# Attention chunks reordered, softmax denominators taken with one product over folded row sums

**Profiler page.** The page is one execution under the profiler, slowest core; times in us unless marked ns, Lnnn a source line. Parts: engine busy times, 40 slices in busy tenths (PEclk is TensorE's granted clock), DMA queues, the critical chain, the costliest instruction groups (busy, mean ns, idle before and its releaser), DMA issues.

```text
span 2910.7 us, 45726 instructions; the slowest of 8 cores (2903.1 to 2910.7 us)
## 1 busy us (share of the span) xinstructions
PE 2844.0 (98%) x14224; PEld 1341.7 (46%) x14224; DVE 1521.5 (52%) x2276; ACT 1054.6 (36%) x1378; POOL 724.7 (25%) x650
## 2 busy tenths in 40 slices
PE   5999999999999999999999999998999999999999
PEld 2554464444444444444444444443444444444444
DVE  6842058677578587687686786785111111111111
ACT  3630045456455465455454554563000000000000
POOL 2000013233233333323333332332222222222221
PEclk9999999999999999999999999999999999999999
DMA  9875112222222222222222222258666665666662
GB/s 293 249 202 153 31 45 80 76 75 83 79 78 72 81 82 71 79 82 75 80 77 81 75 83 76 85 170 251 151 147 147 147 153 145 148 148 147 151 145 80
DMA packets 158218, 339.93 MB, mean 117 GB/s; under 512 B 34976, under 2 KB 71200, under 8 KB 156960
## 3 DMA queue, kind: packets, MB, share of 16 engines
q1 hardware_dynamic: 136352, 316.02, 39.9%
q10 hardware_dynamic: 21632, 20.98, 2.4%
HBM read 261.95 MB, written 54.00 MB: 109 GB/s over the span
## 4 chain that ended last, share of the span: by engine, by line
PE 91%; DMA 4%; DVE 2%; ACT 1%; issue 1%; SPq 0%; POOL 0%; ACTq 0%; DVEq 0%; POOLq 0%
PE P L566 35%; PE S L649 20%; PE P L649 10%; PE S L673 8%; PE C L702 8%; PE P L553 5%; DMA st<-wv 1%; PE S L664 1%; PE S L622 1%; PE S L665 1%; PE C L719 1%; DMA wvst<-wv 1%; PE S L539 1%; DVE sacc L903 1%; PE C L528 1%
## 5 line engine op out<-in xcount | busy, mean ns | idle before, releaser
L566 PE MATMUL P<-big,wb 128*128 128x512 bf16 x5120 | 1328.6, 379 | 0.0
L1045 ACT ACTIVATE pT<-S,sml 128x1024 bf16<-128x1024 f32 (+2 forms) x640 | 630.3, 985 | 564.7 <-PE S L673 558.8
L566 PEld LDWEIGHTS P<-big,wb 128*128 128x128 bf16 x5120 | 490.6, 98 | 535.6 <-issue 1.0
L649 PE MATMUL S<-big,wb 128*128 128x512 bf16 x2688 | 597.3, 379 | 0.0
L903 DVE TENSOR_TENSOR sacc<-sacc,pT 128x1024 f32<-128x1024 f32 x288 | 367.0, 1274 | 199.8 <-ACT pT L1045 197.9
L1091 POOL CAST wb<-st 128x1024 bf16<-128x1024 f32 x156 | 283.9, 1820 | 566.7 <-ACT pT L1045 400.9
L1100 POOL TENSOR_TENSOR pT<-pT,cm 128x256 bf16<-128x256 bf16 x256 | 213.0, 832 | 829.6 <-ACT pT L1045 827.6
L649 PEld LDWEIGHTS S<-big,wb 128*128 128x128 bf16 x2688 | 262.9, 98 | 317.0
L1069 ACT ACTIVATE gs<-C 128x512 f32<-128x512 f32 x128 | 76.3, 597 | 818.6 <-PE C L719 818.6
L1112 POOL TENSOR_TENSOR ob<-ob,xr 128x512 f32<-128x512 f32 x128 | 191.4, 1495 | 719.5 <-DVE ob L926 708.8
L702 PE MATMUL C<-pT,vb 128*128 128x512 bf16 (+3 forms) x1280 | 340.0, 347 | 3.5 <-POOL pT L1103 2.2
(11 more groups left out here) (70 smaller groups left out, 1719.1 us busy)
## 6 DMA issues: line engine op xcount, KB each, us to landing
st<-wq SPq DMA_DIRECT2D x128, 512.0 KB, 4.0
st<-wo SPq DMA_DIRECT2D x128, 512.0 KB, 5.8
xs<-x_tok SPq DMA_DIRECT2D x64, 512.0 KB, 7.1
xr<-xT SPq DMA_DIRECT2D x128, 256.0 KB, 4.7
outT<-ob SPq DMA_DIRECT2D x128, 256.0 KB, 3.5
evs<-ev SPq DMA_DIRECT2D x304, 64.0 KB, 2.0
st<-wk SPq DMA_DIRECT2D x32, 512.0 KB, 4.2
ctxs<-ctst SPq DMA_DIRECT2D x120, 128.0 KB, 2.3
```

Of the source, the lines that this page charges most:

```text
L566: mm = pe.matmul(P[u % 2][:, :], wb[i % 2][:, c * 128:(c + 1) * 128], bigc(tc, c), start=(c == 0), stop=(c == NEC - 1))
L649: mm = pe.matmul(obank(u), wb[SIDX[("o", eb)] % 2][:, c * 128:(c + 1) * 128], bigc(tc, c), start=(c == 0), stop=(c == NEC - 1))
L1045: a.activation(pT[PR[n] % 4][:, e0:e1], S[n % 2][:, e0:e1], AF.Exp, bias=sml[:, C_SH:C_SH + 1], scale=ISQ).then_inc(act_d)
```

**Starting point.**

| what | us |
|---|---|
| time, median of 3 runs | 2914.21 |
| the profiled execution's own time | 2912.2 |
| its span (slowest core, core 2) | 2910.7 |
| spans of the 8 cores | 2903.1 to 2910.7 |
| TensorE matmul busy | 2844.0 (98%) |
| VectorE busy | 1521.5 (52%) |
| ScalarE busy | 1054.6 (36%) |
| GpSimd busy | 724.7 (25%) |

**Reference program.**

```python
xn = layernorm(x)                                  # x: 8 x 2048 x 4096, one batch element per core
q, k, v = xn @ Wq.T, xn @ Wk.T, xn @ Wv.T          # 32 query heads, 8 key/value heads, head size 128
q, k = rope(q), rope(k)
scores = q @ k.T / sqrt(128)                       # causal: the upper triangle is masked
attn = softmax(scores)
s = (attn @ v) @ Wo.T
router = 8 * softmax(xn @ Wr.T + br)               # 8 low-rank experts of rank 16
g = silu(2 * sum_h router_h * (xn @ A_h.T) @ B_h.T)
out = x + s * g
```

**Patch.** The chunks of a head run in the order 1, 2, 0 with 3, the two tiles of chunk 0 standing within chunk 3; a chunk's `C` bank and `sacc` buffer come from a table. D tiles stand five tiles behind the last tile of their chunk. The folded sums are folded once more, from 128 to 64 rows, by a copy and an add on VectorE. ScalarE writes the high bfloat16 part into rows 0 to 63 of one tile `hl`, two tiles after the chunk's last; VectorE writes the low part into rows 64 to 127, three tiles after. One product with ones sums both. The last chunk of all is split on VectorE alone.

```diff
 for _hg in range(NS):
-    TILES += [(_hg, "A", 0, 0), (_hg, "B", 0, 0)]
+    TILES += [(_hg, "A", 1, 0), (_hg, "B", 1, 0), (_hg, "F", 1, 0), (_hg, "F", 1, 1)]
     if _hg:
         TILES += [(_hg - 1, "D", 3, 0)]
-    for _tq in range(1, 4):
-        TILES += [(_hg, "A", _tq, 0), (_hg, "B", _tq, 0), (_hg, "F", _tq, 0), (_hg, "D", _tq - 1, 0)]
-        TILES += [(_hg, "F", _tq, f) for f in range(1, 2 * _tq)]
+    TILES += [(_hg, "A", 2, 0), (_hg, "B", 2, 0), (_hg, "F", 2, 0), (_hg, "F", 2, 1), (_hg, "D", 1, 0)]
+    TILES += [(_hg, "F", 2, 2), (_hg, "F", 2, 3)]
+    TILES += [(_hg, "A", 3, 0), (_hg, "B", 3, 0), (_hg, "F", 3, 0), (_hg, "F", 3, 1), (_hg, "D", 2, 0)]
+    TILES += [(_hg, "A", 0, 0), (_hg, "B", 0, 0), (_hg, "F", 3, 2), (_hg, "F", 3, 3), (_hg, "F", 3, 4)]
+    if _hg < NS - 1:
+        TILES += [(_hg, "F", 3, 5), (_hg, "D", 0, 0)]
+    else:
+        TILES += [(_hg, "D", 0, 0), (_hg, "F", 3, 5)]
 TILES += [(NS - 1, "D", 3, 0)]
+def chunk(hg, tq):
+    return 4 * hg + (2, 0, 1, 3)[tq]
+BANK, BEFORE = {}, {}
+for _hg in range(NS):
+    for _tq in (1, 2, 0, 3):
+        _ck = chunk(_hg, _tq)
+        BANK[_ck] = (_hg + (_tq in (0, 2))) % 2
+        BEFORE[_ck] = max([_c for _c in range(_ck) if BANK[_c] == BANK[_ck]], default=None)
...
@@ TensorE, scores(n), a D tile
                     pe.wait_ge(hl_d, ck + 1)
-                    pe.matmul(S[n % 2][:, 0:512], ones[:], hi[:, :], start=True, stop=False)
-                    pe.matmul(S[n % 2][:, 0:512], ones[:], lo[:, :], start=False, stop=True
+                    pe.matmul(S[n % 2][:, 0:512], ones[:], hl[ck % 2][:, :], start=True, stop=True
                               ).then_inc(sc_mm)
@@ TensorE, product with the values
                     if kd == "A":
-                        if ck >= 2:
-                            pe.wait_ge(cx_d, ck - 1)
+                        if BEFORE[ck] is not None:
+                            pe.wait_ge(cx_d, BEFORE[ck] + 1)
@@ VectorE, at the start of tile n
+                if n - 3 in LAST_OF and LAST_OF[n - 3] < 4 * NS - 1:
+                    ck = LAST_OF[n - 3]
+                    v.wait_ge(h_a, ck + 1)
+                    if ck >= 2:
+                        v.wait_ge(sc_mm, D_AT[ck - 2] + 1)
+                    v.tensor_tensor(hl[ck % 2][64:128, :], sacc[BANK[ck]][0:64, 0:512], hl[ck % 2][0:64, :], ALU.subtract
+                                    ).then_inc(hl_d)
@@ VectorE, after the last tile of a chunk
                         v.tensor_tensor(sa[:, 0:512], sa[:, 0:512], sa[:, 512:1024], ALU.add).then_inc(cb_d)
                         v.wait_ge(cb_d, ck + 1)
-                        if ck:
-                            v.wait_ge(sc_mm, D_AT[ck - 1] + 1)
-                            v.wait_ge(hl_d, ck)
-                        v.tensor_copy(hi[:, :], sa[:, 0:512]).then_inc(h_d)
-                        v.wait_ge(h_d, ck + 1)
-                        v.tensor_tensor(lo[:, :], sa[:, 0:512], hi[:, :], ALU.subtract).then_inc(hl_d)
+                        v.tensor_copy(sa[0:64, 512:1024], sa[64:128, 0:512]).then_inc(mu_d)
+                        v.wait_ge(mu_d, ck + 1)
+                        v.tensor_tensor(sa[0:64, 0:512], sa[0:64, 0:512], sa[0:64, 512:1024], ALU.add).then_inc(fd_d)
...
@@ ScalarE, after the exponential of tile n
+                if n - 2 in LAST_OF and LAST_OF[n - 2] < 4 * NS - 1:
+                    ck = LAST_OF[n - 2]
+                    a.wait_ge(fd_d, ck + 1)
+                    if ck >= 2:
+                        a.wait_ge(sc_mm, D_AT[ck - 2] + 1)
+                    a.copy(hl[ck % 2][0:64, :], sacc[BANK[ck]][0:64, 0:512]).then_inc(h_a)
```

More of the change, by code:

```diff
@@ L144 @@
     if _kd == "D":
-        D_AT[4 * _hg + _tq] = _n
+        D_AT[chunk(_hg, _tq)] = _n
     else:
@@ L148 @@
         _mk += _kd in "AB"
-        LASTP[4 * _hg + _tq] = _n
+        LASTP[chunk(_hg, _tq)] = _n
     MK.append(_mk)
@@ L153 @@
 for _n, (_hg, _kd, _tq, _f) in enumerate(TILES):
-    if _kd == "A" and _tq == 0:
+    if _kd == "A" and _tq == 1:
         H_FIRST[_hg] = _n
@@ L201 @@
 NCB = (NS - 2) // 5
-CTX_TILES = ((6, 8, 10, 12, 14, 16), (17, 19, 21, 23, 25, 27), (29, 31, 33, 35, 37, 39), (41, 42, 43, 44, 45, 46))
+CTX_TILES = ((8, 10, 11, 13, 15, 16), (17, 19, 21, 23, 25, 27), (29, 31, 33, 35, 37, 39), (41, 42, 43, 44, 45, 46))
 CTX_AT = {}
@@ L267, in build_nc @@
         sacc = [at("sacc0", R + 49664, 1024, F32), at("sacc1", ST + 4096, 1024, F32)]
-        hi = at("hi", R + 53760, 512, BF16)
-        lo = at("lo", R + 54784, 512, BF16)
+        hl = [at("hl%d" % i, R + 53760 + 1024 * i, 512, BF16) for i in range(2)]
         rd = at("rd", R + 55808, 512, F32)
@@ L334, in build_nc @@
         pv_mm = sem("pv_mm")
-        sum_d, cb_d, h_d, hl_d = sem("sum_d"), sem("cb_d"), sem("h_d"), sem("hl_d")
+        sum_d, cb_d, hl_d = sem("sum_d"), sem("cb_d"), sem("hl_d")
+        mu_d, fd_d = sem("mu_d"), sem("fd_d")
+        h_a, h_v = sem("h_a"), sem("h_v")
         rd_d, cx_d = sem("rd_d"), sem("cx_d")
@@ L449, in _ @@
                     hg, _, tq, _ = TILES[n - 1]
-                    ck = 4 * hg + tq
+                    ck = chunk(hg, tq)
                     sp.wait_ge(cx_d, ck + 1)
@@ L647, in o_part @@
                 if eb == 0 and c >= NS - 2:
-                    pe.wait_ge(cx_d, 4 * c + tc + 1)
+                    pe.wait_ge(cx_d, chunk(c, tc) + 1)
                 mm = pe.matmul(obank(u), wb[SIDX[("o", eb)] % 2][:, c * 128:(c + 1) * 128], bigc(tc, c),
@@ L656, in scores @@
                 hg, kd, tq, f = TILES[n]
-                h, ck = hg // GQ, 4 * hg + tq
+                h, ck = hg // GQ, chunk(hg, tq)
                 if n < 2:
@@ L689, in _ @@
                     hg, kd, tq, f = TILES[m]
-                    h, ck = hg // GQ, 4 * hg + tq
+                    h, ck = hg // GQ, chunk(hg, tq)
                     if kd == "A":
-                        if ck >= 2:
-                            pe.wait_ge(cx_d, ck - 1)
+                        if BEFORE[ck] is not None:
+                            pe.wait_ge(cx_d, BEFORE[ck] + 1)
                         else:
                             pe.wait_ge(lt_ev, TBL)
-                        if tq == 0 and hg % GQ == 0:
+                        if tq == 1 and hg % GQ == 0:
                             pe.wait_ge(v_ld[h % 2], 16 * (h // 2 + 1))
@@ L701, in _ @@
                     for j, o, w, t0 in parts(kd, tq, f):
-                        mm = pe.matmul(C[ck % 2][:, t0:t0 + w], vb[h % 2][:, j * 128:(j + 1) * 128],
+                        mm = pe.matmul(C[BANK[ck]][:, t0:t0 + w], vb[h % 2][:, j * 128:(j + 1) * 128],
                                        pT[PR[m] % 4][:, o:o + w], start=(j == 4 * tq),
@@ L867, in _ @@
                             v.wait_ge(ct_st[ck % 2], 16 * (ck // 2))
-                        v.tensor_tensor(ctst[ck % 2][:, :], C[ck % 2][:, :], rd[:, :], ALU.mult).then_inc(cx_d)
+                        v.tensor_tensor(ctst[ck % 2][:, :], C[BANK[ck]][:, :], rd[:, :], ALU.mult).then_inc(cx_d)
                     else:
                         v.wait_ge(pj_mm, NU - TCH + tq + 1)
-                        v.tensor_tensor(bigc(tq, hg), C[ck % 2][:, :], rd[:, :], ALU.mult).then_inc(cx_d)
+                        v.tensor_tensor(bigc(tq, hg), C[BANK[ck]][:, :], rd[:, :], ALU.mult).then_inc(cx_d)
                 if n < NT and TILES[n][1] != "D":
                     hg, kd, tq, f = TILES[n]
-                    ck = 4 * hg + tq
-                    sa = sacc[ck % 2]
+                    ck = chunk(hg, tq)
+                    sa = sacc[BANK[ck]]
                     p = pT[PR[n] % 4]
                     if kd == "A" and tq == 0:
-                        if ck >= 2:
-                            v.wait_ge(hl_d, ck - 1)
+                        if BEFORE[ck] is not None:
+                            v.wait_ge(hl_d, BEFORE[ck] + 1)
                         v.memset(sa[:, 0:128], 0.0)
@@ L907, in _ @@
                         v.wait_ge(cb_d, ck + 1)
-                        if ck:
-                            v.wait_ge(sc_mm, D_AT[ck - 1] + 1)
-                            v.wait_ge(hl_d, ck)
-                        v.tensor_copy(hi[:, :], sa[:, 0:512]).then_inc(h_d)
-                        v.wait_ge(h_d, ck + 1)
-                        v.tensor_tensor(lo[:, :], sa[:, 0:512], hi[:, :], ALU.subtract).then_inc(hl_d)
+                        v.tensor_copy(sa[0:64, 512:1024], sa[64:128, 0:512]).then_inc(mu_d)
+                        v.wait_ge(mu_d, ck + 1)
+                        v.tensor_tensor(sa[0:64, 0:512], sa[0:64, 0:512], sa[0:64, 512:1024], ALU.add).then_inc(fd_d)
+                        if ck == 4 * NS - 1:
+                            v.wait_ge(fd_d, ck + 1)
+                            v.wait_ge(sc_mm, D_AT[ck - 2] + 1)
+                            v.tensor_copy(hl[ck % 2][0:64, :], sa[0:64, 0:512]).then_inc(h_v)
+                            v.wait_ge(h_v, 1)
```

(2 more changed lines are left out.)

**Outcome.** The kernel now needs 2.1% more time.

The changed kernel took 2975.41 us (2971.8 to 3030.8, 4 runs) against 2913.3 us before (2911.76 to 2915.74, 4 runs): ratio 1.0213, 95% interval 1.0197 to 1.0228. It is slower by 62 us, where 22 us less had been forecast.

What follows compares the result with a forecast made beforehand. The prediction took TensorE to bound the attention stage, with VectorE just keeping up: 2914.2 us less 27.6 us for removed products plus 5 us for first and last heads and stalls gave 2891 us, range 2880 to 2908 us.

Steps and rivals of the forecast that it cites:

- TensorE as the bound before: Attention stage: TensorE sets the pace, busy 39.93 of 40 us in the late window at granted clock 1.00.
- 27.6 us for 128 products of 0.216 us: Products with ones on TensorE: one of two 512-column products removed per chunk, 0.216 us each, saves 27.6 us.
- The later denominators: Later place of the denominators: can also take the 2.3 us of waits for the low part; nothing counted for it.
- VectorE's net addition of 0.75 us per chunk: VectorE, each chunk: copy and add of 64 x 512 gained, high-part cast lost, about 0.57 + 0.75 - 0.57 us.
- It should just fit: VectorE, heads projecting only queries: work rises from 36 of 43.5 us to 39 of about 42.6 us, and still fits.
- The more even spread of chunk ends: Chunk ends within a head: spread more evenly, the reason VectorE's added work should just fit; no separate size given.
- 5 us for the first and last heads and scattered stalls: First and last heads, with less TensorE filler so VectorE paces them, and scattered stalls: 5 us charged.
- The rival near 2978 us: 23 query-only heads: VectorE idle time unusable, 92 chunks expose 0.75 plus 0.24 us, 91 less 27.6 us; slower 0.07.
- ScalarE's cast: ScalarE, each chunk: gets a copy of about 0.57 us, like its other evacuations; it has room.

**Why the prediction was wrong: VectorE did not get the fold done in time.**

**The main cause.** Folding the row sums from 128 to 64 rows puts a copy and an add, 1.46 us, on VectorE in each of 128 chunks, and in the heads with only query units VectorE does not get both done without holding up TensorE. Without the two the changed kernel took 2877.6 us, with them 2975.2 us: the fold costs 97.6 us, the rest of the change gains 35.7 us, and 62 us are lost. Put into the kernel before without any reordering, with both parts on VectorE, the fold and the single product took 2972.5 us.

**TensorE as the bound before: right.** In a stretch of heads with only query units it was busy 49.94 of 50 us. It held only up to the change, though; after it TensorE is busy 46.77 us in the same window, and what it waits for most in the heads is VectorE: the scaling that frees a bank (41.9 us in all) and the low part (10.4 us).

**27.6 us for 128 products of 0.216 us: right as far as it can be seen.** The new order with two products and no fold took 2908.9 us, the changed kernel without the fold 2877.6 us. The difference, 31.3 us, also holds the cast that VectorE no longer does and a low part of 64 rows instead of 128.

**The later denominators worth 2.3 us at most and counted as nothing: a small term, read too small.** The 2.3 us of waits for the low part are those from 800 to 1900 us; over the whole span before they were 12.3 us, 9 waits. The new order without the fold, which holds this and more, had the ratio 0.9984 (0.9974 to 0.9995), some 5 us.

**VectorE's net addition of 0.75 us per chunk: about right.** Copy 0.67 and add 0.79 us, less the cast of 0.57 us and 0.07 us on the low part (0.81 to 0.74 us), is 0.82 us; over the span VectorE's busy time rose by 89.4 us, 0.70 us per chunk.

**"It should just fit", 39 of about 42.6 us of a head: this step failed.** It took VectorE's busy time as if an engine in a chain of handovers could be filled to 92%. (The head of 43.5 us behind it is 44.0 to 45.0 us in the trace, which leaves the share as it is.) In the window from 1080 to 1130 us VectorE was busy 40.75 us before and 40.72 us after: it did not get fuller, the heads got longer. The runs that left out parts show the edge. With neither half of the fold VectorE is at 35.33 us there and TensorE full; either half alone costs 23 to 28 us, the second one 70 to 74 us. The more even spread of chunk ends, given as the reason why it should fit, was worth little: with fold, cast and low part all on VectorE the old order took 2972.5 us and the new one 2960.2 us.

**5 us for the first and last heads and scattered stalls: far too small, as a result.** In the prediction's sum the term stands at 2975.2 - 2913.3 + 27.6 = 89.5 us. The last head alone, from the last denominator of the head before to its own, went from 38.8 to 47.1 us. By the two profiles TensorE's idle time grew by 59.7 us, and its busy time, which should have fallen by the 27.6 us, rose by 3.3 us; its mean granted clock was 0.988, where it had been 0.996. (The sum itself is 2891.6 us, which rounds to 2892 and not 2891; nothing hangs on it.)

**The rival near 2978 us came out close to the time, in part by luck, and 0.07 was too little for it.** It put 0.75 us of work and 0.24 us of an extra step of each chunk in the heads with only query units on the path, 91 us less 27.6 us, where 89.5 us less 27.6 us came. But it had VectorE's idle time as latency that nothing can use, and then each half of the fold would have cost about half; the first half cost 23 to 28 us of 97.6. It had no loss in the first and last heads and none by the clock. ScalarE's wait for the fold, which it named, is in the trace (153.5 us ahead of 85 casts) but is a smaller part: with the cast put on VectorE the kernel took 2960.2 us, 15 us less. With cast and low part one tile later that wait fell to 7.9 us, and the kernel took 3036.7 us.

**ScalarE's cast, counted as nothing since ScalarE has room: it cost 15 us.** The cast on ScalarE made the kernel slower than the cast on VectorE, 2975.2 against 2960.2 us; probably because ScalarE works in order and its next exponentials stand behind it, but no run shows this apart. The Trainium skill ("Perfetto Trace Analysis", section "Optimizing Scalar/DVE Operations") says that with VectorE saturated, moving some work to ScalarE may make sense; with the fold in place the measurement goes the other way here.

What is not settled is where VectorE's limit comes from: from the time of its own work, or from the length of the chain of steps at a chunk's end. The copy and the add lengthen both, and no run did their work off that chain. Busy time alone is no limit near 41 of 50 us: with the cast on VectorE it reached 43.69 us (1030 to 1080 us) and the kernel was faster, with the fold in the old order 44.02 us (880 to 930 us) and it was not. From 400 to 2060 us of the changed kernel VectorE's largest waits are for ScalarE's exponentials (97.4 and 83.7 us) and for the cast (48.3 us), which wait for TensorE and for VectorE in turn. More buffers for the probabilities were not tried.

**What to carry to other kernels.**

A product saved on TensorE is worth its time only while the engines that feed it keep up; read their busy share in the stage where the change acts, for the densest heads, not over the span (VectorE: 52% of the span, 82% there). A busy share of 82% does not say that the other 18% can be had: here VectorE took half of the new work for about a quarter of its price, and the second half cost the rest. So price work that is added to such an engine in full as one bound. Where one engine is near its limit, leave out its new work in one run and half of it in the next: similar halves with very unequal prices show a limit.

**What the runs showed of the hardware.**

Halving the rows does not halve VectorE's time: the add of 64 x 512 took 0.788 us on average, that of 128 x 512 0.765 us.

The copy of 64 x 512 in float32 took 0.422 us at the least, 0.670 us on average from 800 to 1900 us and 1.075 us at most; 1.07 us was taken by one that began while a cast of GpSimd ran (1273.18 to 1274.66 us). The Trainium skill ("SBUF — State Buffer", section "Who interferes with whom") has the two engines share a pair of ports under an exclusive lock; that the long copy lies beside GpSimd's cast agrees with it, though with the copy kept and the add left out the kernel took 2905.4 us, so this is not what the loss hangs on.

TensorE's granted clock was lower where it had stalled. It changes between two levels, 1.2 and 2.4 GHz, and the mean, as a share of the higher, was 0.91 from 1980 to 2030 us and 0.86 from 2030 to 2080 us of the changed kernel, where TensorE was busy 41.82 and 39.85 of 50 us. Not every stall did this: from 1080 to 1130 us it was busy 46.77 us and the clock stayed at 1.00. Over the core's span the mean was 0.988; without the fold the cores stood at 0.995 to 0.997. So TensorE's busy time did not fall by the products that went: 2847.3 us after against 2844.0 us before. Without the fold the same 14,096 matmuls were busy 34.0 us less, by its page

```profile
PE 2813.3 (98%) x14096; PEld 1330.3 (46%) x14096; DVE 1421.5 (49%) x2149; ACT 1122.4 (39%) x1505; POOL 630.3 (22%) x650
```

That is a third of the 98.5 us between the two spans (2973.7 and 2875.2 us). An estimate of the clock's part from the mean clocks, 0.012 of 2973.7 us less 0.003 of 2875.2 us, is 27 us at most, so the lower clock can have made about a quarter of what the fold costs; most of it is waiting.
